# Value matmuls of an attention stage: one group of four heads at a time, or two behind each other

### What is the reference?

```python
q = jnp.transpose(qkv, (0, 2, 1, 3))
scores = jnp.einsum('bhsd,bhtd->bhst', q, q) / np.sqrt(D)
attn = jax.nn.softmax(scores, axis=-1)
ctx = jnp.einsum('bhst,bhtd->bhsd', attn, q)
```

### What was edited?

After the scores of a step, `pair_pe` issued one ready value group, or none in a step with background work, or more where more than two groups were behind. Now a step without background work issues two groups if at least two are ready, and otherwise none. A backlog of more than two is still worked off in any step, and the last two steps of a pair still issue all that is ready. The number of matmuls and their data are the same.

```diff
@@ -847,7 +847,12 @@
             pe.wait_ge(self.exp_done, n * self.STEPS + (k + 1))
             self.scores(pe, k)
             ready = sum(self.exp_for(g) <= k - self.SC for g in range(2 * self.UNIT))
-            at_once = 2 * self.UNIT if k >= self.STEPS else 0 if k in background else 1
+            if k >= self.STEPS:
+                at_once = 2 * self.UNIT
+            elif k in background or ready - done < 2:
+                at_once = 0
+            else:
+                at_once = 2
             for _ in range(max(min(ready - done, at_once), ready - done - self.PV_BEHIND)):
                 self.values(pe, done, n)
                 done += 1
```

### What does the profiler show before the change?

How to read it: one execution, slowest core, us unless ns; L and a number is a source line. 1 busy time by engine, 2 the same in 40 slices (tenths; PEclk the granted TensorE clock), 3 DMA queues, 4 the chain that set the end, 5 groups by cost and what they waited for, 6 DMA issues and landing times. The chain is left out here.

```text
span 9436.8 us, 174491 instructions
## 1 busy us (share of the span) xinstructions
PE 7802.9 (83%) x59313; PEld 2201.4 (23%) x59313; DVE 3736.5 (40%) x14147; ACT 7721.0 (82%) x6216; POOL 1114.3 (12%) x1165
## 2 busy tenths in 40 slices
PE   4343888888889999898999999989988888888648
PEld 1343122222222222222222222222211111122224
DVE  3455333333334445444444444454422122233431
ACT  1121899999999999999999999999999999987441
POOL 0443111111111111111111111111000000000000
PEclk7676999999999999999999999999999999988775
DMA  6543111111111111111111111111100000000025
GB/s 213 142 127 100 52 46 47 46 47 47 45 46 50 50 47 49 47 48 50 49 49 50 47 47 48 50 47 47 29 7 7 7 6 7 7 15 12 24 61 178
DMA packets 514894, 493.44 MB, mean 52 GB/s; under 512 B 227913, under 2 KB 417033, under 8 KB 513426
## 3 DMA queue, kind: packets, MB, share of 16 engines
q0 software_dynamic: 92880, 304.42, 11.2%
q1 hardware_dynamic: 421058, 176.26, 7.1%
HBM read 398.77 MB, written 81.79 MB: 51 GB/s over the span
## 5 line engine op out<-in xcount | busy, mean ns | idle before, releaser
L870 ACT ACTIVATE e<-sc 128x1536 f32<-128x1536 f32 x5376 | 7308.5, 1631 | 432.0 <-PE sc L806 425.7
L825 PE MATMUL acc<-e,v_cur 128*9 128x512 f32 x32256 | 4473.8, 617 | 83.7 <-DVE acc_sb L761 78.6
L806 PE MATMUL sc<-b_unit,a_cur 32*128 32x512 f16 x16390 | 2236.9, 394 | 729.9 <-ACT e L870 618.4
L806 PEld LDWEIGHTS sc<-b_unit,a_cur 32*128 32x128 f16 x16390 | 545.0, 91 | 4708.5 <-ACT e L870 4207.2
L531 POOL DMA_INDIRECT corners<-table,idx_st x873 | 839.7, 962 | 5029.4 <-ACT e L870 4900.1
L825 PEld LDWEIGHTS acc<-e,v_cur 128*9 128x9 f32 x32256 | 494.8, 89 | 1138.8 <-issue 1113.1
L555 DVE SCALAR_TENSOR_TENSOR val<-corners,w_st,val 128x128 f32<-128x128 f32 x2619 | 711.2, 344 | 7.8 <-DVE ctx_t L774 7.6
L761 DVE COPY acc_sb<-acc 128x512 f32<-128x512 f32 x129 | 89.1, 691 | 1104.6 <-PE acc L825 1011.9
L453 ACT COPY cf_val_t<-cf_ps_t 128x512 f32<-128x512 f32 (+1 forms) x96 | 44.4, 478 | 494.3 <-remote 288.1
L478 PE MATMUL cf_ps_t<-ident,cf_val 128*128 128x128 f32 x1152 | 179.8, 312 | 286.1 <-issue 207.1
L569 DVE COPY val_t<-misc 128x512 f32<-128x512 f32 (+1 forms) x288 | 160.7, 558 | 520.1 <-PE misc L602 520.1
(11 more groups left out here) (325 smaller groups left out, 4957.1 us busy)
## 6 DMA issues: line engine op xcount, KB each, us to landing
table<-pix SPq DMA_DIRECT2D x16, 2304.0 KB, 18.4
ew<-in_ew SPq DMA_DIRECT2D x16, 1024.0 KB, 5.4
ew<-in_ew SPq DMA_DIRECT2D x64, 256.0 KB, 6.1
corners<-table,idx_st POOLq DMA_INDIRECT x873
x_ch<-in_x SPq DMA_DIRECT2D x4, 2048.0 KB, 10.4
qn<-q SPq DMA_DIRECT2D x64, 128.0 KB
ctx<-ctx_t SPq DMA_DIRECT2D x128, 64.0 KB, 1.8
out<-y SPq DMA_DIRECT2D x32, 256.0 KB, 2.0
```

The costliest lines, as they stand in the source:

```text
L806: last = self.nc.tensor.matmul(self.sc[k % self.SC][:, i, :], self.a[rows, t * P:(t + 1) * P], self.bst[s][rows, :], start=True, stop=True)
L825: last = self.nc.tensor.matmul(self.acc[32 * h:32 * h + self.E1, :], self.v[:, t, h, :], self.e_of(j)[:, i, :], start=(t == 0), stop=(t == ...
L870: self.nc.scalar.activation(self.e_of(j)[:], self.sc[k % self.SC][:, 0:width, :], ACT.Exp, scale=1.0 / HD ** 0.5).then_inc(self.exp_done, 1)
```

### How fast was the old version?

| what | value |
|---|---|
| time, median of 3 runs | 9397.22 us (9391.51 to 9401.02) |
| time of the profiled execution | 9438.65 us |
| its span in the profile | 9436.8 us |
| TensorE (PE) busy | 7802.9 us, 83% |
| ScalarE (ACT) busy | 7721.0 us, 82% |
| VectorE (DVE) busy | 3736.5 us, 40% |
| exponentials `e<-sc`, L870 | 5376 instructions, 7308.5 us |
| value matmuls `acc<-e,v_cur`, L825 | 4473.8 us |
| score matmuls `sc<-b_unit,a_cur`, L806 | 2236.9 us |
| idle time of ACT before `e<-sc` | 432.0 us, 425.7 us of it ended by the scores |

### What did the forecast say?

The prediction took ScalarE to set the pace in the attention stage. It summed 9397 + 190 (stalls) - 40 (relief) to about 9550 us, 1.6% slower, between 9420 and 9700 us.

### Faster or slower?

Run time went up by 2.8%.

The changed kernel takes 9664.98 us (median of 9 runs), the kernel before 9399.12 us (median of 10). The ratio is 1.0284, with a 95% interval of 1.0264 to 1.0304: the change makes the kernel 2.8% slower, 266 us. One of the nine runs took 10144.56 us, at a granted clock of 0.79 in place of 0.92, and is left out of the ratio. The profiled execution took 9655.42 us; that of before, at 9438.65 us, was 39 us slower than its median, so that the two traces differ by 217 us only. The ratios here are not formed from the medians and differ from their quotient by up to 0.2%.

What follows compares the result with a forecast made beforehand.

Steps and rivals of the forecast that it cites:

- Slack and stall per double step: Attention stage: a step may be 0.67 us late unseen, a double step is 0.81 us late; ScalarE stands 0.14 us.
- Which double steps stall: Attention pairs: doubles two steps after another are free, others stall; some 21 stalls, 3 us per pair, 190 us in all.
- What TensorE saves is not time: TensorE in the attention stage: its total is not the limit, so what it saves is not time saved; no size.
- What the rest of the pair gives back: Saved alternations and late-pair background steps with fewer forced groups give back perhaps 0.6 us per pair, 40 us in all.

### Why was the prediction right, and which term was off?

In this part a double step is a step of TensorE in which two value groups, of eight matmuls each, stand behind each other between the scores of one step and the next. A pair has 86 exponentials, and its middle is exponentials 11 to 66.

**Main cause.** In the attention stage ScalarE sets the pace, 1.342 us for an exponential, and a step of TensorE may be up to 0.67 us longer than that before ScalarE stands. A double step is 2.16 us long, 0.82 us over the pace. So ScalarE stands for 0.15 us behind each double step that comes three or more steps after the one before, which are two of three. In the changed kernel's trace that is 0.15 us behind each of 786 double steps in the middle of the first 60 pairs, 110 us. With the second of the two groups cut from 512 to 384 columns, in the same order, the step took 1.94 us, these stalls were gone and the kernel took 9441.98 us in place of 9664.98, beside 9369.69 us for the kernel before. With groups issued later still, but one at a time, it took 9333.61 us.

**Slack and stall per double step: right.** The prediction read from the old trace that a step may be 0.67 us late unseen and a double step is 0.81 us late, and forecast 0.14 us. Measured: 0.15 us.

**Which double steps stall: right.** It said that of three double steps the one that comes two steps after another is free, since its scores were issued early. Measured in the middle of pairs: 0 us in the median behind 408 of those, 0.15 us behind 786 others. It forecast 21 stalling double steps per pair; the code has about 20 that stand three or more steps apart. Over the whole of the first 60 pairs 1103 such steps at full clock lost 185 us, where 21 of 0.14 us per pair make 176 us.

**What TensorE saves is not time: right.** TensorE's busy time fell by 319 us and the kernel got 266 us slower.

**What the rest of the pair gives back: wrong, and the reason why 9550 us was forecast and 9665 us measured.** The prediction took 40 us off, for an alternation saved at each double step and for crowded background steps late in a pair that carry fewer value groups. The 0.6 us per pair was a guess; no run measures it. In the first 60 pairs the changed kernel lost 282 us more than before, 161 us in the middle of pairs and 121 us at their ends and starts. The stalls above explain 185 us of it. So what was to give 38 us back there cost 97 us. Some relief was real: in exponentials 67 to 85 of those pairs, background steps that also had to carry a value group lost 52 us in the trace before, and the changed kernel has none of them. More was lost in two ways that the prediction had not read from the schedule and the trace. First, dense background work pushes double steps directly behind each other: 104 times ScalarE then lost 0.75 us, 78 us in all. The timeline of PE in the changed kernel shows one:

```profile
7250.42 0.39 PE L806 MATMUL sc<-b_unit,a_cur 32*128 32x512 f16 x3
7250.74 1.91 PE L825 MATMUL acc<-e,v_cur 128*9 128x512 f32 x16
7252.58 0.39 PE L806 MATMUL sc<-b_unit,a_cur 32*128 32x512 f16 x3
7252.90 1.90 PE L825 MATMUL acc<-e,v_cur 128*9 128x512 f32 x16
7254.73 0.60 PE L806 MATMUL sc<-b_unit,a_cur 32*128 32x512 f16 x6
```

Two double steps take 4.3 us (7250.42 to 7254.73) in which ScalarE needs 2.7. Second, a double step costs far more where TensorE's clock is halved. At the start of a pair, after TensorE had stood for 2.93 us, the changed kernel has this, at a granted clock of 0.51 over 7146 to 7152.4 us:

```profile
7148.85 3.60 PE L825 MATMUL acc<-e,v_cur 128*9 128x512 f32 x16
...
7152.90 5.63 ACT L875 ACTIVATE e<-sc 128x1536 f32<-128x1536 f32 x4 [1.96 <-PE sc L806]
```

and the kernel before, at the same place, single groups between scores (granted clock 0.66 over 7055 to 7060 us):

```profile
7056.09 1.69 PE L825 MATMUL acc<-e,v_cur 128*9 128x512 f32 x8
7057.72 0.61 PE L806 MATMUL sc<-b_unit,a_cur 32*128 32x512 f16 x3
7058.26 1.77 PE L825 MATMUL acc<-e,v_cur 128*9 128x512 f32 x8
```

A double group takes 3.53 us to the next scores, a single one 1.63 and 1.70 us: behind some 90 double steps at half clock outside the middle ScalarE lost 2.2 us each. The kernel before loses at half clock too, so that the difference is far less than these 200 us: some 300 us there against some 330, and how much of the difference is the clock's depends on which exponentials one counts as hit by it. The Trainium skill gives the clock in "TensorE: Matmul & The Clock Gate" (Part 1, What's actually happening) as 1.2 or 2.4 GHz, by how busy the array has been. The trace agrees with two such levels: the two groups of a double step take 1.90 us at full clock and 3.60 us at half clock.

In the last four pairs the kernel did get faster, but by the clock: in the traces they took 538 us in place of 602, at a granted clock of 0.96 in place of 0.83. A kernel with double steps in those four pairs alone gained less in the timed runs: 9352.52 us against 9369.69, a ratio of 0.9973. The sum by the traces: 161 + 121 - 65 = 217 us, the difference of the two profiled executions; the timed medians differ by 266 us, as the profiled execution of before was 39 us above its median and that of the changed kernel 10 us below.

### What carries over to other kernels?

Where two engines hand two buffers back and forth, work out how late a step of the one may be before the other stands. Take the time from a step's start to the end of what it feeds, at the pace, and take off the same time when the consumer is waiting: here 2.63 less 1.96 us, 0.67 us of slack. A step up to pace plus slack, 2.01 us here, was free. What went beyond it was lost each time, however idle the engine was on average, except behind a double step that came only two steps after another. Filler work was cheap here one piece at a time, and steps over the bound showed as a slightly slower pace rather than as gaps. Then look in the schedule for places where two long steps meet, and in the trace for places where the clock is halved: the bound is passed there by far more.

### What did the runs show of the hardware that was not expected?

The length of an exponential's record followed the slack and not the work. Over some 50 us of the middle of a pair the records were, minimum, median, maximum in ns, for the kernel before and for the changed one:

```profile
L870 ACT ACTIVATE e<-sc x42: 1458/1692/1912, 6943.9 to 6999.6; 128x1536 f32<-128x1536 f32 x42
```

```profile
L875 ACT ACTIVATE e<-sc x36: 1445/1451/1485, 7154.2 to 7202.6; 128x1536 f32<-128x1536 f32 x36
```

The instruction and the shape are the same, and the changed kernel, with the shorter records, is the slower one. The ends were 1.343 us apart in the median in both. With slack a record began 0.35 us before the end of the one before, without it 0.11 us; 1.45 us is the record of an exponential whose scores came just in time or late.

The kernel before varied from 9339.81 to 9433.05 us over 28 runs, the kernel that issues its groups later but one at a time from 9329.12 to 9343.03 over 5. The halved clock may be a part of that: of the 32 pairs with convolution and feed-forward work in one execution of the kernel before, three took 118.6 us with the clock never halved, and eight took about 126 us with 17 us at half clock. Whether a more even clock is what makes the other kernel's times more even was not tested.
